# A two-layer cross network on one core: the first layer's outputs permuted over the partitions, copies that read every eighth partition, sums over all partitions

### Which function is being tuned?

```python
def _cin(x, weights, biases):            # x: 512 x 32 x 64, two layers of size 128
    B, F, D = x.shape
    hidden = x
    finals = []
    n_layers = len(weights)
    for i, (w, b) in enumerate(zip(weights, biases)):
        size = w.shape[0]
        z = jnp.einsum('bhd,bfd->bhfd', hidden, x).reshape(B, hidden.shape[1] * F, D)
        y = jnp.einsum('bcd,oc->bod', z, w) + b[None, :, None]
        y = jax.nn.relu(y)
        if i != n_layers - 1:
            hidden, direct = (y[:, :size // 2, :], y[:, size // 2:, :])
        else:
            direct = y
        finals.append(direct)
    return jnp.concatenate(finals, axis=1).sum(-1)
```

### Which lines change?

The first layer's outputs are put in another order by a permutation of its weights and biases on the host. The hidden rows now lie on the even partitions and the direct rows on the odd ones. Transfer q reads the 16 partitions that start at 4 * (q % 2) + 2 * (q // 2) and go in steps of eight, instead of 16 * q to 16 * q + 15. sum0 works on all 128 partitions, writes its elementwise result to a tile of its own, `unused`, instead of in place, and the output takes the sums of the odd partitions.

```diff
--- before.py
+++ after.py
@@ -120,7 +120,10 @@
         bh, bl = sb("bh", [P, B_RING, 2, C], F32R), sb("bl", [P, B_RING, 2, C], F32R)
         ah, al = sb("ah", [P, A_RING, 2, C], F32R), sb("al", [P, A_RING, 2, C], F32R)
 
+
+
         y0r, y1r = sb("y0r", [P, C]), sb("y1r", [P, C])
+        unused = sb("unused", [P, C])
         hid8 = sb("hid8", [P, HID_RING, QUARTERS, C])
         sums0, sums1 = sb("sums0", [P, N // D]), sb("sums1", [P, N // D])
 
@@ -250,7 +253,7 @@
                 sp.wait_ge(s_relu0, n + 1 + past)
                 for q in range(QUARTERS):
                     s_in = (s_hid_a_in, s_hid_b_in)[q // 2][n % 2]
-                    copies = y0r[q * H:(q + 1) * H, :].unsqueeze(1).broadcast_to([H, G, C])
+                    copies = y0r[4 * (q % 2) + 2 * (q // 2):P:G, :].unsqueeze(1).broadcast_to([H, G, C])
                     sp.dma_start(hid8[:, n % HID_RING, q, :], copies).then_inc(s_in, 16)
 
             load(0, 0)
@@ -287,7 +290,7 @@
 
             blocks(sp, iteration)
             sp.wait_ge(s_sum0, SB * NB)
-            sp.dma_start(out[0:HID, :], sums0[HID:P, :]).then_inc(s_out, 16)
+            sp.dma_start(out[0:HID, :], sums0[1:P:2, :]).then_inc(s_out, 16)
             sp.wait_ge(s_sum1, NB)
             sp.dma_start(out[HID:HID + P, :], sums1[:, :]).then_inc(s_out, 16)
             sp.wait_ge(s_out, 32)
@@ -411,8 +414,8 @@
             def sum0(n, i, past):
 
                 act.wait_ge(s_relu0, n + 1 + past)
-                rows = y0r[HID:P, i * D:(i + 1) * D]
-                nc.scalar.activation(rows, rows, ACT.Copy, accum_out=sums0[HID:P, bass.ds(n * SB + i + SB * past, 1)]
+                nc.scalar.activation(unused[:, i * D:(i + 1) * D], y0r[:, i * D:(i + 1) * D], ACT.Copy,
+                                     accum_out=sums0[:, bass.ds(n * SB + i + SB * past, 1)]
                                      ).then_inc(s_sum0, 1)
 
             def relu1(b, past):
@@ -692,7 +695,9 @@
     x = x.transpose(1, 0, 2).reshape(F_, B * D_)
     x_rows = np.ascontiguousarray(np.concatenate([x, x[:16]], axis=0))
 
-    w0 = np.asarray(L0_rec_w0).T.reshape(F_, F_, -1)
+    first = np.arange(64).reshape(2, 2, 16).transpose(2, 1, 0).reshape(-1)
+    order0 = np.stack([first, np.arange(64, 128)], axis=1).reshape(-1)
+    w0 = np.asarray(L0_rec_w0)[order0].T.reshape(F_, F_, -1)
     i = np.arange(F_)
     near = np.stack([w0[i, (i + k) % F_] for k in range(17)]).reshape(17 * F_, -1)
     far = np.stack([w0[(i + k) % F_, i] for k in range(17)]).reshape(17 * F_, -1)
@@ -704,7 +709,7 @@
         "w0_near": np.ascontiguousarray(near),
         "w0_far": np.ascontiguousarray(far),
         "w1_tiles": np.ascontiguousarray(w1),
-        "b0": np.ascontiguousarray(np.asarray(L0_rec_b0).reshape(-1, 1)),
+        "b0": np.ascontiguousarray(np.asarray(L0_rec_b0)[order0].reshape(-1, 1)),
         "b1": np.ascontiguousarray(np.asarray(L0_rec_b1).reshape(-1, 1)),
     }
     nc = bacc.Bacc("TRN2", target_bir_lowering=False, num_devices=1)
```

### What did one profiled run look like?

The page is one execution under the profiler, slowest core; times in us unless marked ns, Lnnn a source line. Parts: engine busy times, 40 slices in busy tenths (PEclk is TensorE's granted clock), DMA queues, the critical chain, the costliest instruction groups (busy, mean ns, idle before and its releaser), DMA issues.

```text
span 1177.8 us, 15148 instructions
## 1 busy us (share of the span) xinstructions
PE 1065.0 (90%) x3843; PEld 731.5 (62%) x3843; DVE 962.7 (82%) x853; ACT 748.0 (64%) x1671; POOL 963.4 (82%) x386
## 2 busy tenths in 40 slices
PE   6479989999898998999999898999998998999998
PEld 2246666666666666666666666666665676666665
DVE  2557898888888888888889789888879888889888
ACT  1255676576676676676576576667667667667664
POOL 1177988888988888988888888888888898898872
PEclk8779999999999999999999999999999999999999
DMA  4454565554554555555565455455455455455542
GB/s 128 124 147 128 150 152 136 145 152 133 142 149 136 138 153 135 140 150 134 139 154 147 129 149 146 134 147 150 131 143 152 131 147 148 131 145 154 132 76 47
DMA packets 87395, 162.08 MB, mean 138 GB/s; under 512 B 7880, under 2 KB 9192, under 8 KB 87208
## 3 DMA queue, kind: packets, MB, share of 16 engines
q1 hardware_dynamic: 86296, 161.02, 52.4%
q10 hardware_dynamic: 1040, 0.51, 0.2%
HBM read 93.96 MB, written 0.39 MB: 80 GB/s over the span
## 4 chain that ended last, share of the span: by engine, by line
POOL 48%; issue 17%; SPq 15%; DMA 14%; DVE 3%; POOLq 1%; PE 0%; ACT 0%; ACTq 0%; DVEq 0%
POOL sql L339 18%; POOL rot L323 11%; DMA x<-x_rows 11%; POOL al L352 10%; SPq L215 8%; POOL xz L334 5%; POOL xzs L346 4%; SPq L254 2%; SPq L223 2%; SPq L219 2%; DMA hid<-y0r 2%; DVE bl L544 1%; DVE za L529 1%; DMA za<-w_far 1%; DMA rot<-x_rows 1%
## 5 line engine op out<-in xcount | busy, mean ns | idle before, releaser
L438 ACT ACTIVATE bh<-zb 128x1024 fp32r<-128x1024 f32 x256 | 261.4, 1021 | 368.9 <-DVE zb L538 365.5
L529 DVE TENSOR_TENSOR za<-xb,hid 128x1024 f32<-128x1024 f32 x256 | 311.3, 1216 | 151.8 <-DMA hid<-y0r 151.8
L339 POOL TENSOR_TENSOR sql<-rot,sqh 128x2048 fp32r<-128x2048 f32 x61 | 279.6, 4584 | 104.0 <-ACT sqh L393 104.0
L538 DVE TENSOR_TENSOR zb<-xb,hid 128x1024 f32<-128x1024 f32 x256 | 315.5, 1232 | 14.5 <-DVE bl L544 2.2
L544 DVE TENSOR_TENSOR bl<-zb,bh 128x1024 fp32r<-128x1024 f32 x256 | 312.7, 1221 | 14.7 <-ACT bh L438 13.9
L323 POOL TENSOR_TENSOR rot<-x,rot 128x2048 f32<-128x2048 f32 x62 | 285.7, 4608 | 35.8 <-DMA x<-x_rows 35.3
L649 PE MATMUL y<-za,w1n 128*128 128x512 f32 x640 | 300.6, 600 | 0.0
L352 POOL TENSOR_TENSOR al<-za,ah 128x1024 fp32r<-128x1024 f32 (+1 forms) x128 | 236.2, 1845 | 29.4 <-ACT ah L431 20.3
L629 PE MATMUL y<-bh,w1h 128*128 128x512 f32 x512 | 228.6, 447 | 0.0
L629 PE MATMUL y<-bh,w1l 128*128 128x512 f32 x512 | 203.9, 398 | 0.0
L649 PEld LDWEIGHTS y<-za,w1n 128*128 128x128 f32 x640 | 124.0, 194 | 106.8 <-issue 91.9
(11 more groups left out here) (48 smaller groups left out, 1133.1 us busy)
## 6 DMA issues: line engine op xcount, KB each, us to landing
rot<-x_rows SPq DMA_DIRECT2D x256, 256.0 KB
hid<-y0r SPq DMA_DIRECT2D x256, 256.0 KB, 7.0
x<-x_rows SPq DMA_DIRECT2D x64, 256.0 KB
rot<-x_rows SPq DMA_DIRECT2D x128, 64.0 KB, 8.2
za<-w_tiles SPq DMA_DIRECT2D x1, 1024.0 KB, 8.6
za<-w_near ACTq DMA_DIRECT2D x1, 256.0 KB, 3.0
out<-sums SPq DMA_DIRECT2D x1, 256.0 KB, 2.0
za<-w_far ACTq DMA_DIRECT2D x1, 192.0 KB, 4.2
```

The source lines that it names most:

```text
L339: done(nc.gpsimd.tensor_tensor(sql[:, n % SQ_RING], rot[:, n % 2], sqh[:, n % SQ_RING], ALU.subtract), s_square_low, splits0_done(n, past))
L438: nc.scalar.activation(bh[:, unit(b, v) % B_RING], zb_of(b, v), ACT.Copy).then_inc(s_b_high, 1)
L529: nc.vector.tensor_tensor(za[:, u % Z_RING], fields, hid8[:, b % HID_RING, 0:2, :], ALU.mult).then_inc(s_a, 1)
L538: nc.vector.tensor_tensor(zb_of(b, v), fields, hid8[:, b % HID_RING, 2:4, :], ALU.mult).then_inc(s_b, 1)
```

### What were the times without the change?

| | before |
|---|---|
| time, median of 3 runs | 1180.51 us (1178.62 to 1183.92) |
| profiled execution, its own time | 1179.82 us |
| its span in the trace | 1177.8 us |
| TensorE matmul busy | 1065.0 us, 90% |
| VectorE busy | 962.7 us, 82% |
| GpSimd busy | 963.4 us, 82% |
| ScalarE busy | 748.0 us, 64% |
| mean DMA rate | 138 GB/s |
| granted TensorE clock, mean | 0.97 |

### What did the forecast say?

It took VectorE's products (14.7 us of a 17.65 us block) plus the 2.5 us wait for copies as the bound. Saving 1.2 us times 63 blocks, 76 us off 1180.5, gave 1105 us, between 1070 and 1155.

### Did it help?

Change in run time: +4.9%.

The changed kernel takes 1239.22 us (median, 1238.73 to 1240.90) against 1181.36 us for the kernel before in the same series: the ratio is 1.0493, with a 95% interval of 1.0466 to 1.0519. It is slower by 58 us, 0.9 us for each of the 64 blocks when the first and last ones are counted in. The forecast was 1105 us.

The account below looks back on a forecast made before the run.

Parts of the forecast that it names:

- The copies are slow per engine because they crowd on 16 neighbouring partitions: Copies of hidden rows: 12 to 17 GB/s per engine against about 31 for loads of x, from crowding on the source.
- Loads at 20% busy and near 100 GB/s fill the time between the copies, and cost nothing: Loads of x between copies: 20% busy, near 100 GB/s, about 31 GB/s per busy engine; no cost counted for them.
- A quicker source takes 3 us or more off the landing of the copies, more than the wait of 2.5 us: Landing of copies, 7.6 us: a doubled rate per engine removes 3 us or more, against VectorE's 2.5 us wait a block.
- The wait lies on a cycle (copies, products, relu0, the next copies), taken as the bound: VectorE's 2.5 us wait a block: products need landed copies, relu0 follows the first product, the next copies wait for relu0.
- ScalarE should not notice the sums over 128 partitions: ScalarE's sums over 128 partitions instead of 64 are as long in the free dimension, so no added time was expected.
- The rival on the other side: Scattered source partitions slow the copies' reads by 1 us of 7.6, each block starts 1 us later: 1240 us; slower: 0.04.
- The gain of 76 us: Whole kernel: a block near 16.4 us instead of 17.65, 1.2 us times 63 blocks, off 1180.5 us.

### Why was the prediction wrong?

The cause of the outcome, 1239 us against 1181 us: four of the 16 DMA engines carry nearly all loads of x and are hardly ever idle, before and after. Each has 196 packets of 2 KB a block, the others 36. Copies from a scattered source ran in a shorter and denser burst on the twelve other engines, and during it the packets of the four advanced more slowly. A block has four loads into `rot`, and the last two of them run beside the burst: on the slowest engine they took 3.37 and 4.02 us instead of 2.82 and 3.20 us, while the first two did not grow. Together the four went from 11.61 to 12.70 us, and the block from 17.57 to 18.58 us. With the loads of `rot` regrouped so that they go to sixteen engines, the kernel before took 1091.8 us and the changed kernel 1081.3 us: the loss of 4.9% turned into a gain of 1.0%.

- **The copies are slow per engine because they crowd on 16 neighbouring partitions: right as far as the runs go; a scattered source makes them quicker.** Before, 9% of the 2 KB packets between 300 and 900 us took over 300 ns; after, 0.1%. The copies left twelve engines 6.6 us after their issue instead of 8.8 us. The Trainium skill, "SBUF — State Buffer", section "Door 1: The DMA port swizzle", has partitions 0 to 15 on four of 16 ports, with about four times the rate of one; by its map every eighth of 128 partitions reaches eight. The direction agrees with these packets; no run here separates single ports.
- **Loads at 20% busy and near 100 GB/s fill the time between the copies, and cost nothing: the step that failed.** The figures were read as a light load between bursts. They were four engines at full rate: 2 KB every 80 to 82.5 ns on each of four is about 100 GB/s, and four of 16 is a busy share of a quarter. The shape in the code said so: the loads' first dimension is four. The Trainium skill, "DMA: Bandwidth & Descriptors", section "Rules for kernel authors", warns that an outermost dimension smaller than 16 confines a transfer to that many engines; the trace agrees, with four engines active for about half of the time before and 65% after.
- **A quicker source takes 3 us or more off the landing of the copies, more than the wait of 2.5 us: wrong.** On twelve engines 2.2 us went: the four copies were done 6.6 us after the first one's issue instead of 8.8 us. But a transfer has landed when its last engine has. On the loaded engines the copies stand behind loads issued up to 11.5 us before their turn, so there the last copy landed after 13.4 us instead of 12.4 us, and VectorE's wait grew from 2.5 to 3.2 us a block.
- **The wait lies on a cycle (copies, products, relu0, the next copies), taken as the bound: wrong.** The cycle exists, but the four engines' throughput set its length. With the source of the copies untouched and only the loads spread, VectorE's wait for the copies over the whole run fell from 151.8 us to 0.3 us and the time by 7.5%.
- **ScalarE should not notice the sums over 128 partitions: right.** With the sums alone changed the kernel took 1179.1 us, a ratio of 0.9988 (0.9973 to 1.0003).
- **The rival on the other side, that scattered source partitions make the reads slower, named 1240 us; that this is nearly the measured time is chance.** The runs refute its reason: the scattered reads were quicker, and the loads beside them were slowed.
- **The gain of 76 us** was sized by VectorE's wait and the next engines' limits. With spread loads the scattered source gains 10 us; spreading the loads by itself gains 89 us.

That the burst slows the four engines rests on three things. The added time sits in their third and fourth loads, which run beside the burst, and not in the first two or in their copies; and each of these loads was issued at least 5 us before the slowest engine came to it, so it never waited for one. With copies read from every fourth of 64 partitions, a burst nearly as quick, the four loads took 12.37 us and the kernel 1208 us, between the two. With the copies moved onto the same four engines, so that no burst ran beside them (1633 us, since each then had 292 packets a block), the four loads took 10.9 us. What the packets contend for (the ports that they write, the paths between, the memory) was not separated and stays open, and so does why a source on all 128 partitions costs more than one on 64. One of the four engines ends 4 to 6 us after the other three and is the one that VectorE waits for; why it trails was not looked into.

### What carries over to other kernels?

Read a DMA busy share together with the shape of the transfers: a steady share of a quarter may be four engines that are full, and an average hides them. Before speeding up one transfer, see which engines carry what and which of them reports last; a quicker transfer on engines with time to spare can slow the ones that set the time. Here it paid to balance the loads first (7.5%); only then was the scattered source worth its 1%.

### What did the hardware show unexpectedly?

An engine's cost of a 2 KB packet depended on what the other engines did. On the slowest of the four loaded ones, a load of 32 packets took 2.64 us (median) with only the four at work, 82.5 ns a packet; the load that suffered most took on average 3.20 us (100 ns) beside the slow burst of copies and 4.02 us (126 ns) beside the quick one. In slices of 2 us between 500 and 580 us the sixteen engines together reached at most 293 GB/s (with copies from every eighth partition and the loads spread), 2.9 times what four of them move alone, not four times.
